# Gathers paced by GpSimd's own clearing, tile 1 prepared behind steps of layer 1, tiles 5 to 8 transposed as f32 and copied by DMA

## The chip, the cores and the metric

The kernel runs on the 8 cores of one Trainium2 chip. The batch of 2048 is split evenly: each core computes 256 samples, with no exchange between cores. The metric is the device time of one launch in microseconds, which is that of the slowest core.

## The reference

A recommendation model with a compressed interaction network (CIN) and a small MLP:

```
e  = stack(tbl_f[ids[:, f]] for f in 39 tables)        # e: [2048, 39, 16], f32
y0 = relu(einsum over pairs (u, v): W0[o, u*39+v] * e[b,u,d] * e[b,v,d] + b0)      # 128 outputs
next_hidden, direct0 = y0[:, :64], y0[:, 64:]
direct1 = relu(einsum over pairs (h, m): W1[o, h*39+m] * next_hidden[b,h,d] * e[b,m,d] + b1)  # 128
z  = sum over d of concat(direct0, direct1)            # 192 features a sample
h  = concat(z, dense_ctx)                              # 208
y  = relu(relu(h @ W_top1 + b) @ W_top2 + b) @ W_top3
```

## The kernel before

**Tiles.** A core's 256 samples are cut into nine tiles: two of 16 samples (tiles 0 and 1) and seven of 32 (tiles 2 to 8). A tile has (16 values of d) x (samples) columns: 256 or 512.

**Gathers.** GpSimd fetches embedding rows by indirect DMAs (L379). One gather fetches one row of 16 f32 for each of 128 partitions; the partitions hold four groups of ten features times 32 samples. Tile 0 and 1 take 5 gathers each, the others 10: 80 in all, numbered `at`. The first ten go without a wait. Each later one waits for a step of the compute: for `w_done` (TensorE has done a step's products) or `z_made` (VectorE has made a step's pair products), by the list `paces()`.

**Splitting and transposing ("preparing") a tile.** ScalarE (`round_part`, L568) and VectorE (`rests`, L727 and L731) split the f32 rows into three bf16 parts. VectorE transposes the parts (`transpose_parts`, L741; for a half tile L748, L751, L754) into `ep`. TensorE multiplies `ep` with selection matrices of zeros and ones, which puts f32 sums of the three parts into PSUM with features in the order wanted. `replicate_base(t)` (L407, L408) makes two such products: the "bent" rows, one factor of layer 0, and slot 0 of the rotations. `base_out(t)` (L584, ScalarE) copies both to `rots[t % 2]` in SBUF. `PREPARE[t]` says behind which step (tile round, position; -1 is ahead of the first) the three parts of this work stand: rests, transposes, base products.

**Rotations.** Pair products need the features in 20 rotated orders. For tile 0, and layer 0 of tiles 1 to 3, TensorE makes each by selection products (`replicate`, L417) in PSUM. For the rest, `copy_features(t)` (L590, L591) lets ScalarE's DMA queue write five copies of the 39 feature rows to a DRAM buffer `copies`. Then SP's queue, once both copies have landed (`copied`), reads seven runs of rotated rows back into `rots[t % 2]` (`rotations`, L347), each run behind the step of tile t - 2 that last used its place. So two tiles' rotations exist at a time.

**Steps.** Layer 0 has 7 chunks of up to 117 pairs in four steps, layer 1 has 20 chunks of 128 in ten steps. VectorE makes the pair products z of a step, two chunks at once (`pair_products`, L719), into one of eight buffers. TensorE multiplies z with the weights (`products`, L431), two steps behind. Round t holds layer 1 of tile t with the four layer-0 steps of tile t + 1 set in behind its sixth step (in round 3 behind its eighth, `LATE_ORDER`). Layer 1 of a tile needs `layer0_out` (L600, L605: ScalarE's relu of layer 0, written twice to `y2`). `layer1_out` (L612) and `sum_over_d` (L760, VectorE) finish a tile.

**Order on ScalarE.** One list at the end of its block: for t from 2 on, `prepare(t + 2)`, then for t of 4 or more `base_out(t + 2)` and its copies, then `layer0_out(t + 1)`, then for t under 4 `base_out(t + 2)` and its copies, then `layer1_out(t)`. Each engine runs its list in order, and a wait holds all behind it.

**MLP.** It runs for tiles 0 to 5 in round 7 and for the rest at the end.

## Time and profile before

| | |
|---|---|
| Median of 3 runs | 237.84 us (237.67 to 240.0) |
| The profiled execution | 239.25 us, span of its slowest core (core 3) 237.4 us |
| TensorE busy on core 3 | 219.7 us (93%), 633 instructions |
| VectorE busy | 160.4 us (68%) |
| ScalarE busy | 45.5 us (19%) |
| GpSimd busy | 93.5 us (39%), 93.3 of it in 80 gathers of 1166 ns in the mean |
| DMA | 44.33 MB, mean 187 GB/s |
| Chain that ended last | TensorE 74%, DMA 9%, VectorE 9% |

A launch is as long as its slowest core, so 237.4 us of span are what counts, and 1.85 us lie around it. The chain row says that TensorE's own instructions make up three quarters of what sets the end. All rows below are of the profiled execution and, but for the list of cores, of core 3.

### The profile page before, as it was taken

To read this page: it belongs to the slowest core of one execution; us is meant where nothing else is said; L and a number is where in the kernel's file an instruction comes from. 1 tells how busy PE (TensorE), PEld (TensorE's weight loads), DVE (VectorE), ACT (ScalarE), POOL (GpSimd) and SP (SyncE) were. 2 spreads that over 40 slices of the span, in tenths; PEclk is the share of its full clock that TensorE was granted. 3 is DMA by queue.
4 is the path that set the end of the run, shared out by engine and by line. 5 is a ranking of instruction groups with operands and counts; after the bars stand their busy time and mean duration, and the time that the engine had idled before them with its cause. 6 is when DMAs were issued, how large, how long until landed. Compare 5 with 4: busy or idle time off the path is not lost.

```text
span 237.4 us, 1924 instructions; the slowest of 8 cores (229.6 to 237.4 us)
## 1 busy us (share of the span) xinstructions
PE 219.7 (93%) x633; PEld 106.8 (45%) x633; DVE 160.4 (68%) x181; ACT 45.5 (19%) x85; POOL 93.5 (39%) x84
## 2 busy tenths in 40 slices
PE   0496999996999999999988999999999999999996
PEld 0144777652444434443433344434443663434444
DVE  3088468766748991959369999398929874199212
ACT  2024022123100510114113111211121310310011
POOL 3766465772735688777836982000000000000000
PEclk9999799999799999999999999999999999999999
DMA  5636693389949996993599899989919910000000
GB/s 141 158 77 172 143 218 90 71 179 260 345 139 266 284 328 202 250 360 92 136 294 375 214 291 343 317 220 339 326 27 360 390 59 0 0 0 3 0 0 0
DMA packets 27528, 44.33 MB, mean 187 GB/s; under 512 B 4004, under 2 KB 8729, under 8 KB 27518
## 3 DMA queue, kind: packets, MB, share of 16 engines
q1 hardware_dynamic: 22470, 40.18, 54.2%
q0 software_dynamic: 2560, 0.66, 5.2%
q10 hardware_dynamic: 2488, 3.37, 4.2%
q8 instruction: 5, 0.08, 0.1%
q14 instruction: 5, 0.04, 0.1%
HBM read 41.20 MB, written 3.00 MB: 186 GB/s over the span
## 4 chain that ended last, share of the span: by engine, by line
PE 74%; DMA 9%; DVE 9%; issue 4%; POOL 2%; ACT 1%; DVEq 0%
PE ps L431 66%; DMA rows<-tables,idx 5%; DVE z L719 4%; DMA rots<-copies 4%; PE ps L417 3%; POOL rows L379 2%; PE ps L469 1%; PE ps L453 1%; DVE feats L760 1%; PE ps L502 1%; ACT parts L568 1%; PE ps L407 1%; DVE wide L748 1%; PE ps L408 1%; PE ps L462 0%
## 5 line engine op out<-in xcount | busy, mean ns | idle before, releaser
L431 PE MATMUL ps<-z,w1s 128*128 128x512 f32 (+3 forms) x360 | 148.2, 559 | 0.7 <-DVE z L719 0.7
L379 POOL DMA_INDIRECT rows<-tables,idx x80 | 93.3, 1166 | 50.4 <-DVE z L719 32.4
L719 DVE TENSOR_TENSOR z<-rots,y 128x1024 f32<-128x1024 f32 (+1 forms) x80 | 87.6, 1150 | 23.5 <-ACT y L600 20.3
L431 PEld LDWEIGHTS ps<-z,w1s 128*128 128x128 f32 (+1 forms) x360 | 67.6, 194 | 73.3 <-issue 65.6
L431 PE MATMUL ps<-z,w0s 117*128 117x512 f32 (+1 forms) x126 | 51.6, 546 | 1.2 <-DVE z L719 1.2
L431 PEld LDWEIGHTS ps<-z,w0s 117*128 117x128 f32 x126 | 23.0, 189 | 23.8 <-issue 20.5
L719 DVE TENSOR_TENSOR z<-rots 117x1024 f32<-117x1024 f32 (+1 forms) x20 | 20.9, 1085 | 11.9 <-DMA rots<-copies 5.8
L600 ACT ACTIVATE y<-ps,bias 64x512 f32<-64x512 f32 (+1 forms) x18 | 11.4, 635 | 56.3 <-PE ps L431 56.0
L719 DVE TENSOR_TENSOR z<-ps,rots 117x512 f32<-117x512 f32 (+2 forms) x16 | 13.5, 856 | 9.4 <-PE ps L417 8.6
L584 ACT ACTIVATE rots<-ps 128x1024 f32<-128x1024 f32 (+2 forms) x9 | 8.2, 907 | 28.8 <-PE ps L408 27.4
L760 DVE TENSOR_REDUCE feats<-relus 128x64 f32<-128x1024 f32 (+1 forms) x8 | 13.5, 1682 | 0.0
L485 PE MATMUL ps<-top1b 128*128 128x512 bf16 x13 | 4.9, 539 | 9.3 <-DMA selb<-sel_bent 9.3
L612 ACT ACTIVATE relus<-ps,bias 128x512 f32<-128x512 f32 (+1 forms) x9 | 5.8, 642 | 34.2 <-PE ps L431 34.2
L417 PE MATMUL ps<-ep,sels 128*128 128x256 bf16 (+1 forms) x48 | 11.4, 317 | 0.7 <-DVE ep L754 0.5
L727 DVE TENSOR_TENSOR rest<-rows 128x160 f32<-128x160 f32 (+1 forms) x9 | 3.7, 409 | 10.7 <-DMA rows<-tables,idx 10.7
L568 ACT ACTIVATE parts<-rows 128x160 bf16<-128x160 bf16 x9 | 4.3, 478 | 29.1 <-DMA rows<-tables,idx 29.1
L719 DVE TENSOR_TENSOR z<-ps,y 128x512 f32<-128x512 f32 x10 | 6.7, 688 | 4.3 <-PE ps L417 4.3
L568 ACT ACTIVATE parts<-rest 128x160 bf16<-128x160 bf16 (+1 forms) x18 | 5.8, 337 | 16.6 <-DVE rest L727 16.5
L771 DVE TENSOR_REDUCE feats<-relus 64x32 f32<-64x512 f32 (+1 forms) x2 | 2.0, 1011 | 9.5 <-ACT relus L612 9.5
L417 PEld LDWEIGHTS ps<-ep,sels 128*128 128x128 bf16 x48 | 4.6, 101 | 6.9 <-issue 2.7
L485 PEld LDWEIGHTS ps<-top1b 128*128 128x128 bf16 x13 | 1.6, 129 | 11.6 <-issue 11.5
L407 PE MATMUL ps<-ep,selb 128*128 128x512 bf16 (+1 forms) x8 | 2.9, 367 | 3.9 <-DVE ep L741 2.1
(52 smaller groups left out, 54.5 us busy)
## 6 DMA issues: line engine op xcount, KB each, us to landing
rots<-copies SPq DMA_DIRECT2D x42, 768.0 KB, 11.7
rots<-copies SPq DMA_DIRECT2D x6, 384.0 KB, 7.1
copies<-rots ACTq DMA_DIRECT2D x7, 234.0 KB
rows<-tables,idx POOLq DMA_INDIRECT x80, 6.2
copies<-rots ACTq DMA_DIRECT2D x7, 156.0 KB
w1s<-w_all SPq DMA_DIRECT2D x1, 896.0 KB, 4.3
rots<-copies SPq DMA_DIRECT2D x7, 128.0 KB, 15.0
top<-wt SPq DMA_DIRECT2D x1, 512.0 KB
```

The costliest lines, as they stand in the source:

```text
L379: pool.indirect_dma_start(rows[:, t, j * D:(j + 1) * D], None, tables, bass.IndirectOffsetOnAxis(ap=idx[:, at:at + 1], axis=0))\
L407: nc.tensor.matmul(to[:, 0, 0:cols(t)], selb[:, :], ep_of(t), start=True, stop=True)
L417: last = nc.tensor.matmul(to[:, c, 0:cols(t)], sels[:, s, :], ep_of(t), start=True, stop=True)
L431: last = nc.tensor.matmul(acc(layer, t)[:, 0:cols(t)], weights, z[0:r, n % NZ, c, 0:cols(t)], start=first_step and c == 0, stop=final and ...
L485: nc.tensor.matmul(acc(0, 0), blanks[:, 0:128], blanks[:, 0:512], start=True, stop=True)
L568: made = nc.scalar.activation(to, src, ACT.Copy)
L584: nc.scalar.activation(rots[t % 2][:, 0:n, 0:cols(t)], base_bank(t)[:, 0:n, 0:cols(t)], ACT.Copy)\
L600: nc.scalar.activation(y2[half, t % 2, 0:w], acc(0, t)[0:H1, 0:w], ACT.Relu, bias=bias0[0:H1, :])\
L612: nc.scalar.activation(relus[:, t % 2, 0, 0:cols(t)], acc(1, t)[:, 0:cols(t)], ACT.Relu, bias=bias1[:, :])\
L719: nc.vector.tensor_tensor(z[0:r, n % NZ, 0:w, 0:c], operand, factor.unsqueeze(1).to_broadcast([r, w, c]), ALU.mult).then_inc(z_made, 1)
L727: nc.vector.tensor_tensor(rest(t, 1), rows_by_d(t), upper(t, 0), ALU.subtract).then_inc(rest1_made, 1)
L760: nc.vector.tensor_reduce(feats[:, :, STARTS[t]:STARTS[t + 1]], relus[:, t % 2, :, 0:cols(t)].rearrange("p l (d b) -> p l b d", d=D), mybi ...
```

## The change

The gathers from number 5 on wait no more for steps of the compute. In their place GpSimd clears an unused strip of 128 x 256 f32 ahead of each and waits for that clearing's end. Tile 1 is no longer prepared ahead of the first layer-1 step but behind steps 0, 1 and 4 of round 0; ScalarE does only its first rounding ahead of `layer0_out(0)`. Two clearings of `rots` move from ahead of round 0 to behind its steps 8 and 9. For tiles 5 to 8 (`DIRECT`) there are no bf16 parts, no base products and no `base_out`: VectorE transposes the f32 rows in one instruction (`turn`) into `turned`, and ScalarE's queue writes the five copies from there, one DMA for each of four groups of up to ten partitions (`copy_turned`). SP's queue then reads slot 0 and the bent rows from DRAM too: two more transfers ahead of the tile's first run. `copy_turned(t + 2)` stands ahead of `layer0_out(t + 1)` on ScalarE. Rows of tiles 5 to 8 are gathered into two buffers `wide_rows`, so tiles 7 and 8 wait for the transposes of tiles 5 and 6.

```diff
+DIRECT = 5
-PREPARE = {1: ((0, -1), (0, -1), (0, 1)), 2: ((1, 1), (1, 2), (1, 4)), 3: ((2, 0), (2, 1), (2, 2)),
-           4: ((2, 10), (2, 11), (2, 12)), 5: ((3, 8), (3, 9), (3, 11)), 6: ((4, 5), (4, 6), (4, 8))}
-PREPARE.update({k: ((k - 2, 3), (k - 2, 4), (k - 2, 6)) for k in range(7, NT)})
-AT_ONCE = GATHER_AT[2]
+PREPARE = {1: ((0, 0), (0, 1), (0, 4)), 2: ((1, 1), (1, 2), (1, 4)), 3: ((2, 0), (2, 1), (2, 2)),
+           4: ((2, 10), (2, 11), (2, 12)), 5: ((3, 9), None, None), 6: ((4, 6), None, None)}
+PREPARE.update({k: ((k - 2, 4), None, None) for k in range(7, NT)})
+AT_ONCE, STRIP = GATHERS[0], 256
...
         def rotations(t):
...
+                    if t >= DIRECT and j == 0:
+                        sp.dma_start(rot(t, 0, 1), copy_rows(t, first_copy_row(0), 128)).then_inc(rots_in(t, j)[0], 16)
+                        src = bass.AP(tensor=copies.tensor, offset=t * COPIES * F * COLS + bent_row * cols(t),
+                                      ap=[[STRIDE * cols(t), THIRDS], [cols(t), F], [1, cols(t)]])
+                        sp.dma_start(bent_of(t)[0:K0, :], src).then_inc(rots_in(t, j)[0], 16)
...
                 for j in range(GATHERS[t]):
                     at = GATHER_AT[t] + j
-                    k = at - AT_ONCE
-                    if 0 <= k < S0:
-                        pool.wait_ge(w_done, k + 1)
-                    elif k >= S0:
-                        pool.wait_ge(z_made, pace[k - S0] + 1)
-                    pool.indirect_dma_start(rows[:, t, j * D:(j + 1) * D], None, tables,
+                    if at >= AT_ONCE:
+                        nc.gpsimd.memset(strip[:, :], 0.0).then_inc(strip_cleared, 1)
+                        pool.wait_ge(strip_cleared, at - AT_ONCE + 1)
+                    if j == 0 and t >= DIRECT + 2:
+                        pool.wait_ge(ep_made, t - 1)
+                    pool.indirect_dma_start(row_of(t, j), None, tables,
...
+            def copy_turned(t):
+                act.wait_ge(ep_made, t + 1)
+                for g in range(GROUPS):
+                    lo, hi = PER_GROUP * g, min(PER_GROUP * (g + 1), F)
+                    src = turned[32 * g:32 * g + hi - lo, :].unsqueeze(1).to_broadcast([hi - lo, COPIES, COLS])
+                    to = bass.AP(tensor=copies.tensor, offset=(t * COPIES * F + lo) * COLS,
+                                 ap=[[COLS, hi - lo], [F * COLS, COPIES], [1, COLS]])
+                    act.dma_start(to, src).then_inc(copied[t % 2], 16)
...
             base_out(0)
-            prepare(1)
+            round_part(1, 0)
             act.wait_ge(biases_in, 16 * BIASES)
             layer0_out(0)
+            round_part(1, 1)
+            round_part(1, 2)
             base_out(1)
...
             for t in range(2, NT):
-                if t + 2 < NT:
+                if t + 2 < DIRECT:
                     prepare(t + 2)
...
-                if 4 <= t < NT - 2:
-                    base_out(t + 2)
-                    copy_features(t + 2)
+                if DIRECT <= t + 2 < NT:
+                    copy_turned(t + 2)
                 if t + 1 < NT:
                     layer0_out(t + 1)
-                if t < 4:
+                if t + 2 < DIRECT:
                     base_out(t + 2)
                     copy_features(t + 2)
...
+            def turn(t):
+                dve.wait_ge(gathered[t], 16 * GATHERS[t])
+                if t > DIRECT:
+                    dve.wait_ge(copied[(t - 1) % 2], copies_out(t - 1))
+                nc.vector.transpose(turned[:, :], wide_rows[:, t % 2, :].rearrange("p (j d) -> p d j", d=D))\
+                    .then_inc(ep_made, 1)
+
             def rests(t):
+                if t >= DIRECT:
+                    turn(t)
+                    return
...
-            for k in range(2):
-                nc.vector.memset(rots[k][H1:128, 1 + HALF_SLOT, :], 0.0)
...
+                    if t == 0 and p in (8, 9):
+                        nc.vector.memset(rots[p % 2][H1:128, 1 + HALF_SLOT, :], 0.0)
+                    if t == 1 and p in (10, 11):
+                        nc.vector.memset(wide_rows[:, p % 2, PER_GROUP * D:32 * D], 0.0)
```

## Rows read from the trace of the kernel before

**Rows 1.** List of cores: span of each, mean granted TensorE clock.

```profile
core 2: 229.6 us, clock 1.000
core 3: 237.4 us, clock 0.986
core 7: 236.4 us, clock 1.000
```

**Rows 2.** Windows: stretch, length, busy PE, PEld, DVE, ACT, POOL; clock, DMA share, GB/s.

```profile
18.00:27.00 9.00, 7.00 (x30) 4.91 (x29) 6.01 (x12) 2.63 (x6) 5.66 (x6) 0.81 0.54 132
104.00:130.00 26.00, 24.10 (x56) 9.85 (x55) 17.43 (x18) 7.88 (x12) 17.05 (x14) 1.00 0.77 235
...
18.80:19.42 0.62, 0.62 (x6) 0.40 (x3) 0.56 (x3) 0.26 (x1) 0.36 (x1) 1.00 0.62 243
19.80:21.30 1.50, 0.00 (x0) 0.00 (x0) 1.41 (x3) 1.39 (x3) 1.23 (x2) 1.00 0.79 321
...
130.00:228.00 98.00, 98.00 (x252) 44.24 (x251) 70.78 (x65) 15.42 (x30) 12.23 (x8) 1.00 0.56 177
```

**Rows 3.** Timeline, start of round 0: start, length, engine, line, tiles, [idle before, releaser].

```profile
19.78 0.96 ACT L600 ACTIVATE y<-ps,bias 64x256 f32<-64x256 f32 x2
...
21.47 0.28 PE L407 MATMUL ps<-ep,selb 128*128 128x256 bf16 x1 [1.79 <-DVE ep L754]
```

**Rows 4.** Chain of waits in order of time, 21 to 31 us: start, length, what.

```profile
21.33 0.70 DVE z L719
...
29.56 0.87 PE ps L431 x4
30.43 0.22 PE ps L417 x2
```

**Rows 5.** Timeline: gathers number 4, 9, 19, 29 and 49, counted from 0.

```profile
8.76 0.95 POOL L379 DMA_INDIRECT rows<-tables,idx  x1 [0.27 <-issue]
...
14.84 0.94 POOL L379 DMA_INDIRECT rows<-tables,idx  x1 [0.27 <-issue]
...
31.65 0.94 POOL L379 DMA_INDIRECT rows<-tables,idx  x1 [1.10 <-DVE z L719]
...
46.96 0.94 POOL L379 DMA_INDIRECT rows<-tables,idx  x1 [0.35 <-DVE z L719]
...
84.28 2.00 POOL L379 DMA_INDIRECT rows<-tables,idx  x1 [0.27 <-issue]
```

**Rows 6.** Timeline: a clearing by GpSimd and one by VectorE.

```profile
0.25 0.10 POOL L894 MEMSET const-float32-0.0<- 128x1 f32 x1 [0.25 <-issue]
...
2.04 0.27 DVE L777 MEMSET feats<- 128x256 f32 x1
```

**Rows 7.** Timeline: tile 3's rows landed, and its base products.

```profile
56.62 0.46 DVE L727 TENSOR_TENSOR rest<-rows 128x160 f32<-128x160 f32 x1 [1.75 <-DMA rows<-tables,idx]
...
59.34 0.38 PE L407 MATMUL ps<-ep,selb 128*128 128x512 bf16 x1 [2.12 <-DVE ep L741]
```

**Rows 8.** Timeline: tile 5 from its transpose to its first pair products.

```profile
97.88 0.71 DVE L741 STREAM_TRANSPOSE ep<-parts 128x512 bf16<-128x512 bf16 x1
...
108.82 0.31 ACTq L590 DMA_DIRECT2D copies<-rots  x1
...
113.43 3.28 SPq L347 DMA_DIRECT2D rots<-copies  x4
...
119.54 1.23 DVE L719 TENSOR_TENSOR z<-rots 117x1024 f32<-117x1024 f32 x1 [4.87 <-DMA rots<-copies]
```

**Rows 9.** Chain of waits: a base product of tile 8 (its fellow and tiles 5 to 7 alike).

```profile
168.43 0.22 PE ps L407
```

**Rows 10.** Timeline and DMA issues: tile 1's rotations, and the first use.

```profile
25.61 1.82 SPq L347 DMA_DIRECT2D rots<-copies  x3
...
36.18 1.28 DVE L719 TENSOR_TENSOR z<-rots,y 128x512 f32<-128x512 f32 x2
...
rots<-copies SPq DMA_DIRECT2D x6, 384.0 KB, 7.1
```

More of the change, by code:

```diff
@@ L101, in schedule @@
     return order
-def paces():
-    steps = schedule()
-    return [n for n in range(S0, len(steps)) if WIDTHS[steps[n][0]] == BT or n % 3 < 2]
 def in_psum(t, layer, i):
@@ L186, in dlrm_cin_program @@
         idx = sb("idx", [128, GATHER_AT[NT]], i32)
-        rows = sb("rows", [128, NT, PER_GROUP * D], f32)
+        rows = sb("rows", [128, DIRECT, PER_GROUP * D], f32)
+        wide_rows = sb("wide_rows", [128, 2, 32 * D], f32)
+        turned = sb("turned", [128, COLS], f32)
+        strip = sb("strip", [128, STRIP], f32)
         rest1 = sb("rest1", [128, D, PER_GROUP], f32)
@@ L246, in dlrm_cin_program @@
         zeroed = sem("zeroed")
+        strip_cleared = sem("strip_cleared")
         blanked = sem("blanked")
@@ L291, in bent_of, with copies_out, row_of @@
             return rots[t % 2][:, 0, 0:cols(t)]
-        def nth(t):
-            return t // 2 + t % 2
+        def copies_out(t):
+            return 16 * sum(GROUPS if k >= DIRECT else 2 for k in range(1, t + 1) if k % 2 == t % 2)
         def rots_in(t, j):
-            return run_sems[j][t % 2], 16 * sum(by_dma(k, j) for k in range(t % 2, t + 1, 2))
+            return run_sems[j][t % 2], 16 * sum(by_dma(k, j) + 2 * (j == 0 and k >= DIRECT) for k in range(t % 2, t + 1, 2))
+        def row_of(t, j):
+            return (wide_rows[:, t % 2, j * D:(j + 1) * D] if t >= DIRECT else rows[:, t, j * D:(j + 1) * D])
         def rows_by_d(t):
@@ L335, in _ @@
             sp.dma_start(w1s[:, FIRST_WEIGHTS:C1, :], w1_all[:, FIRST_WEIGHTS:C1, :]).then_inc(w1_in, 16)
+            bent_row = F - STRIDE * (THIRDS - 1)
             def rotations(t):
@@ L349, in _ @@
             for t in range(1, NT):
-                sp.wait_ge(copied[t % 2], 2 * 16 * nth(t))
+                sp.wait_ge(copied[t % 2], copies_out(t))
                 rotations(t)
@@ L368, in _ @@
         def _(pool):
-            pace = paces()
             pool.wait_ge(idx_made, 1)
@@ L441, in mlp_first @@
                     pe.wait_ge(feat0_last, 1)
-                    pe.wait_ge(base_made, NT)
+                    pe.wait_ge(base_made, DIRECT)
                     pe.wait_ge(s_made, run)
@@ L581, in base_out @@
                 if t >= 3:
-                    act.wait_ge(copied[t % 2], 2 * 16 * nth(t - 2))
+                    act.wait_ge(copied[t % 2], copies_out(t - 2))
                 n = 2 if t else 1
@@ L703, in pair_products @@
                         dve.wait_ge(y0_out, 3 * t + 2)
-                    else:
+                    elif t < DIRECT:
                         dve.wait_ge(base_made, t + 1)
```

## The prediction

> **What bounds the kernel now.** I read the spans of the cores first: the time is that of the slowest, and the eight differ by 7.8 us [rows 1]. TensorE is busy for 219.7 of 237.4 us on the slowest, core 3, and from 130 to 228 us it never stops there [rows 2]. So the price of an edit lies in TensorE's own instructions and in the few places where it stands still, and these I took from the windows, the timeline and the chain of waits. There are three. At the start TensorE has nothing until 21.47 us, because the part of VectorE ahead of the first layer-1 product is long [rows 3], and the clock then falls: the granted mean is 0.81 in 18 to 27 us, part of the stretch at 1.2 instead of 2.4 GHz [rows 2]. At 59.34 TensorE has stood 2.12 us, because tile 3's gathers landed at 56.62, some 9.7 us after the last was issued [rows 5, 7]. Between 104 and 130 us it misses 26.0 - 24.1 = 1.9 us [rows 2]: VectorE waits 4.87 us for tile 5's rotations, and those were issued only at 113.43, after the copy-out issued at 108.82, though its transpose was there at 97.88 [rows 8]. ScalarE's queue held it back: base_out(5) stood behind layer0_out(4).
>
> **Part 1, tiles 5 to 8 without base products.** Two products of 0.22 us go from TensorE for each of four tiles: 8 x 0.22 = 1.7 us [rows 9], all on a path where TensorE has no gap: -1.7. VectorE gives up two subtractions and a bf16 transpose and gets one f32 transpose of as many elements, about 0.7 us by the row of the bf16 one [rows 8]; with a strided read it may cost up to twice that. It is no bound here, so 0 either way. ScalarE gives up three roundings and base_out, and issues four copies instead of two; the later two cost under 1 us on its queue and stand ahead of layer0_out by several steps: 0.
>
> **Part 2, tile 5's copy goes ahead of layer0_out(4).** It can be issued right behind the transpose at about 98 us in place of 108.8. Rotations start up to 10 us earlier and VectorE waited 4.87: the wait goes, and with it the whole 1.9 us on core 3 [rows 2, 8]. For tiles 6 to 8 the copy moves up only by some 2 to 3 us, since base products and base_out fall away. Against that SP's queue gets two more transfers ahead of the first run, 256 and 234 KB a tile. The stretch 104 to 130 moved 235 GB/s at a DMA share of 0.77, so about 305 GB/s when full [rows 2]: 490 KB take 1.6 us, less than the lead. I take -1.9 and 0 for the rest; ends: 0 (something else holds the rotations) and -1.9, and for tiles 6 to 8 up to +1.5 if the lead isn't there.
> By the Trainium skill, page "SBUF — State Buffer", section on Door 1, the DMA rate depends on how many of 16 ports the partitions reach, and 10 partitions in each of four groups reach 6. An estimate from that page's 435 GB/s: 390 KB in 2.4 us rather than 0.9, 1.5 us more for each copy; the sum would stay, for tile 5's lead is larger, and no row here shows such a copy.
>
> **Part 3, the start.** Two clearings leave VectorE's path, and tile 1's splitting and transpose move behind steps 0 and 1 of layer 1. Layer 0's output for tile 0 starts at 19.78 and its two halves take 0.96 us, so the first product can start at 20.75 in place of 21.33: -0.6 [rows 3, 4]. But then VectorE has 0.56 us of subtractions behind step 0 and 1.5 us of transposition behind step 1 (now 18.80 to 19.42, and 1.41 us in 19.80 to 21.30 with a last tenth behind it) [rows 2]. A step of half a tile is 0.87 + 0.22 = 1.09 us of TensorE against 0.70 of VectorE [rows 4], so VectorE has 0.4 a step to give: of 2.06 about 1.6 come out as TensorE's wait. Net +1.0 on a core with full clock. On core 3 the first steps also ran partly at the low clock, which cost it some 1.8 us (0.19 of 9.0 us) [rows 2]; if the clock stays up, the net there is -0.8. I take +0.2; ends -0.8 and +1.7. Tile 1's base products come near 26.4 instead of 21.47 [rows 3], so its rotations are issued near 30 and not at 25.61, and the first is needed at 36.18; a run of 384 KB took 7.1 us to land as the median of six, which queue behind each other [rows 10]: just covered, up to +1 if not. The clearings now stand behind steps 8 and 9 of tile 0, in VectorE's gaps of 0.4 us: 0.
>
> **Part 4, the pace of the gathers,** the disputed one. Without a wait a gather comes every 1.21 us (0.94 and a gap of 0.27) [rows 5]. Now each of 75 has a clearing of 128x256 ahead and waits for its end. No row shows that clearing on GpSimd: the nearest are GpSimd's own of 128x1 in 0.10 us (below) and VectorE's of the same size in 0.27 [rows 6]. With no cost to the gap the pace is 1.21 + 0.10 = 1.31; with twice VectorE's time and a second gap it is 1.21 + 0.54 + 0.27 = 2.0. I take 0.27 to 0.31 and 0.06 for the handshake, 1.58, as VectorE's row has the size that counts. Before, the fifth gather started at 8.76, the 20th (last of tile 2) at 31.65 and the 30th (last of tile 3) at 46.96: 1.53 us apiece [rows 5]. At 1.58 they start at 32.5 and 48.3, and tile 1's last at 16.7 instead of 14.84; that lands near 19.2, before ScalarE turns to layer0_out at 19.78. So tile 1 costs 0, and tile 3 comes 1.3 us later at most; as its landing depends on rotations that run beside it, I charge +0.8. From tile 5 on the gathers are many microseconds ahead of their transposes even if VectorE's products stretch them as at 84.28 (2.00 us) [rows 5]; tile 8's wait for tile 6's transpose (about 120 us) leaves 40 us: 0.
> The stretched gathers show that VectorE's products of two SBUF inputs hold up GpSimd. By the Trainium skill, page "SBUF — State Buffer", section on the single rule, they do so only to a GpSimd instruction that reads SBUF, so the clearing would run free; no row here shows it.
>
> **Sum.** -1.7 - 1.9 + 0.2 + 0.8 = -2.6. The profiled execution took 239.25 us (span 237.4 and 1.85 around it), 1.4 above the median of 237.84; so 236.6 for it and 235.2 for the median. Core 7, 236.4 [rows 1], comes out near it: -1.7, +1.0, and its share of the same waits.
>
> **Rivals.**
> A (my forecast, 0.45): pace about 1.5 to 1.65, tile 3 still late, tile 5's wait gone: 235.2, own range 233.5 to 237.5.
> B (0.2): the clearing hides in the gap of 0.27, the pace is 1.3 to 1.45. The 30th gather then starts at 41 to 45, before tile 2's rotations crowd it (issued near 46), and TensorE's 2.12 us go too: -2.1 - 0.8 more, 232.3. For it: 0.10 us for a small clearing [rows 6]. Against: the wait for its end.
> C, slower (0.15): the pace is 1.75 or more. At 1.8 the 20th starts at 35.8 and the 30th at 53.8. Tile 2 then comes 4 us late to a VectorE that has no other work, and tile 3 adds some 2: +6 for the +0.8, 240.4; at 2.0 it is 244. It decides from 1.75 on, where tile 2's data passes 41 us. Against: it takes a clearing of twice VectorE's length.
> D (0.2): the start is worse than counted. TensorE's wait grows from 1.8 us in one piece to about 3.5 us in pieces between 19.7 and 25.3, a longer stretch of low clock follows as in 18 to 27 us now, or tile 1's rotations miss 36: +2 to +3, 237.5.
> That the change does less than it says (tile 5's rotations held by DMA traffic as before) lies between: 237.1, inside D's range.
>
> **Chances.** About 1%, 2.4 us, is what can be told from no change. Faster than 235.5: about 0.6 of A and all of B, and a little of D, 0.49. Slower than 240.2: C's upper part and a tail of D, 0.16. Within: 0.35. The range takes B's lower end and C's beginning: 231 to 240.6.
>
> **What would show it.** Right: no base products after tile 4; first rotations of tile 5 issued before 106 us and no TensorE gap in 104 to 130; gathers 1.5 to 1.65 us apart in the first 50 us; first layer-1 product near 20.8 with a gap of about a microsecond two steps later. Wrong: a clearing far from 0.3 us, tile 2's gathers landing after 41 us, a low clock beyond 30 us, or rotations of tiles 6 to 8 that VectorE waits for.

## The result, and the profile after

The changed kernel takes 242.19 us (median of 10 runs, 240.0 to 246.46) against 238.71 us for the kernel before (10 runs, 237.27 to 240.07): a ratio of 1.0125, 95% interval 1.0073 to 1.0177. A program on all 8 cores has a slower run now and then, whatever the kernel, so the ratio leaves those runs out, while the two medians are of all ten. The changed kernel is slower, by just over the 1% that can be told from no change, and it lies above the range of the prediction (231.0 to 240.6).

The profiled execution of the changed kernel took 243.1 us. The list of its cores, with span and mean granted clock, answers to [rows 1]:

```profile
core 1: 240.7 us, clock 0.972
core 2: 233.3 us, clock 1.000
core 5: 241.0 us, clock 0.986
core 7: 241.3 us, clock 0.979
```

Cores 1, 5 and 7 ran part of it at the low clock, so I read core 2, at full clock before and after: 229.6 us [rows 1] became 233.3. These are its windows, first before, then after (length, busy PE, PEld, DVE, ACT, POOL, granted clock, DMA share, GB/s):

```profile
18.00:27.00 9.00, 7.05 (x40) 5.30 (x39) 6.81 (x14) 2.83 (x7) 5.95 (x7) 1.00 0.50 132
39.00:48.00 9.00, 9.00 (x35) 5.38 (x34) 7.59 (x10) 1.02 (x1) 5.87 (x6) 1.00 0.42 129
104.00:130.00 26.00, 26.00 (x61) 11.09 (x61) 23.26 (x25) 6.31 (x12) 21.73 (x15) 1.00 0.82 269
160.00:180.00 20.00, 20.00 (x59) 9.79 (x58) 15.37 (x14) 4.01 (x7) 0.00 (x0) 1.00 0.78 276
```

```profile
18.00:27.00 9.00, 6.23 (x36) 4.43 (x35) 5.18 (x11) 2.82 (x7) 7.37 (x13) 1.00 0.41 107
39.00:48.00 9.00, 7.59 (x32) 4.89 (x31) 7.45 (x10) 2.65 (x5) 7.64 (x12) 1.00 0.42 106
104.00:130.00 26.00, 25.09 (x57) 9.94 (x55) 20.86 (x19) 3.22 (x5) 22.74 (x24) 1.00 0.82 240
160.00:180.00 20.00, 19.08 (x45) 7.91 (x43) 15.15 (x14) 2.47 (x4) 0.00 (x0) 1.00 0.93 300
```

After the change TensorE stands still in all four: 2.77, 1.41, 0.91 and 0.92 us. Before, it lost 1.95 us in the first window and nothing in the other three. So 4.1 us of idle were added and eight base products (1.7 us) went, which makes 2.4 of the 3.7 us; the other 1.3 us I have not placed. Two lines of the page after, behind one of the page before, carry the change (busy us, mean ns, then idle before and what ended most of it; a page is of the slowest core, core 3 before and core 7 after):

```profile
L719 DVE TENSOR_TENSOR z<-rots 117x1024 f32<-117x1024 f32 (+1 forms) x20 | 20.9, 1085 | 11.9 <-DMA rots<-copies 5.8
...
L739 DVE TENSOR_TENSOR z<-rots 117x1024 f32<-117x1024 f32 (+1 forms) x20 | 20.7, 1087 | 23.6 <-DMA rots<-copies 19.3
L384 POOL MEMSET strip<- 128x256 f32 x75 | 24.4, 325 | 0.1
```

VectorE's wait ahead of the layer-0 products of tiles 4 to 8 doubled: 23.6 us, 19.3 of it ended by rotations, where the page before has 11.9 and 5.8. The chain that ended last is TensorE for 51% (74% before) and DMA for 25% (9%). The timeline of core 2 at the start, at two gathers (20th and 30th), and where tile 2's rows are used (start, length, [idle before, releaser]) answers to [rows 3 to 5]:

```profile
20.13 0.96 ACT L619 ACTIVATE y<-ps,bias 64x256 f32<-64x256 f32 x2 [0.18 <-PE ps L441]
21.12 0.69 DVE L739 TENSOR_TENSOR z<-ps,y 128x512 f32<-128x512 f32 x1 [3.16 <-ACT y L619]
25.18 0.39 PE L427 MATMUL ps<-ep,sels 128*128 128x256 bf16 x2 [0.93 <-DVE z L739]
26.28 0.27 PE L417 MATMUL ps<-ep,selb 128*128 128x256 bf16 x1
...
32.55 0.95 POOL L389 DMA_INDIRECT rows<-tables,idx  x1 [0.27 <-POOL strip L384]
39.68 0.44 DVE L758 TENSOR_TENSOR rest<-rows 128x160 f32<-128x160 f32 x1 [2.71 <-DMA rows<-tables,idx]
...
48.34 0.95 POOL L389 DMA_INDIRECT rows<-tables,idx  x1 [0.27 <-POOL strip L384]
```

And tile 5 on core 2, from its transpose to its first product, answers to [rows 8]:

```profile
94.21 1.04 DVE L747 STREAM_TRANSPOSE turned<-wide_rows 128x512 f32<-128x512 f32 x1
95.28 2.07 ACTq L610 DMA_DIRECT2D copies<-turned  x4
105.70 0.33 SPq L350 DMA_DIRECT2D rots<-copies  x1
106.07 0.85 SPq L353 DMA_DIRECT2D rots<-copies  x1
106.97 10.52 SPq L356 DMA_DIRECT2D rots<-copies  x7
115.85 1.23 DVE L739 TENSOR_TENSOR z<-rots 117x1024 f32<-117x1024 f32 x1 [5.14 <-DMA rots<-copies]
```

Two things are to be seen. The copies go out right behind the transpose, as forecast, but SP passes its wait for them only 10.4 us later. And from there it takes another 10.2 us until VectorE has slot 0 (L350), the bent rows (L353) and the first run (L356), though these are issued within 1.3 us.

### The profile page after: what moved, and what is told of

It reads as the page before. It is cut to its first block, busy times and chain, and to the rows that moved or that the text cites. A ratio compares the mean times of both kernels' runs of the same rounds, so it can differ in the third digit from the quotient of the medians.

```text
span 241.3 us, 1958 instructions; the slowest of 8 cores (231.7 to 241.3 us)
## 1 busy us (share of the span) xinstructions
PE 220.0 (91%) x625; PEld 106.4 (44%) x625; DVE 159.7 (66%) x175; ACT 37.4 (16%) x69; POOL 122.8 (51%) x159
## 2 busy tenths in 40 slices
DMA packets 28636, 46.34 MB, mean 192 GB/s; under 512 B 4132, under 2 KB 8857, under 8 KB 28626
## 4 chain that ended last, share of the span: by engine, by line
PE 51%; DMA 25%; issue 8%; SPq 6%; DVE 6%; ACTq 2%; ACT 1%; DVEq 0%; another core or an unknown queue 0%
PE ps L441 40%; DMA rots<-copies 13%; DMA copies<-turned 6%; PE ps L427 5%; SPq L369 4%; DVE z L739 4%; DMA copies<-rots 3%; DMA selb<-sel_bent 3%; PE ps L495 2%; ACTq L610 1%; SPq L353 1%; PE ps L479 1%; PE ps L463 1%; DVE turned L747 1%; PE ps L512 1%
## 5 line engine op out<-in xcount | busy, mean ns | idle before, releaser
L389 POOL DMA_INDIRECT wide_rows<-tables,idx x40 | 57.8, 1444 | 12.9 <-POOL strip L384 8.7
L441 PE MATMUL ps<-z,w0s 117*128 117x512 f32 (+1 forms) x126 | 53.1, 562 | 2.2 <-DVE z L739 2.2
L389 POOL DMA_INDIRECT rows<-tables,idx x40 | 40.4, 1010 | 13.9 <-issue 5.4
L739 DVE TENSOR_TENSOR z<-rots 117x1024 f32<-117x1024 f32 (+1 forms) x20 | 20.7, 1087 | 23.6 <-DMA rots<-copies 19.3
L441 PEld LDWEIGHTS ps<-z,w0s 117*128 117x128 f32 x126 | 23.6, 194 | 26.7 <-issue 24.3
L619 ACT ACTIVATE y<-ps,bias 64x512 f32<-64x512 f32 (+1 forms) x18 | 11.4, 634 | 100.7 <-PE ps L441 97.9
L384 POOL MEMSET strip<- 128x256 f32 x75 | 24.4, 325 | 0.1
L739 DVE TENSOR_TENSOR z<-ps,y 128x512 f32<-128x512 f32 x10 | 6.9, 690 | 11.4 <-ACT y L619 5.4
L427 PEld LDWEIGHTS ps<-ep,sels 128*128 128x128 bf16 x48 | 4.1, 102 | 14.7 <-issue 10.0
L758 DVE TENSOR_TENSOR rest<-rows 128x160 f32<-128x160 f32 (+1 forms) x5 | 1.9, 377 | 7.7 <-DMA rows<-tables,idx 7.7
L594 ACT ACTIVATE rots<-ps 128x1024 f32<-128x1024 f32 (+2 forms) x5 | 4.1, 811 | 12.6 <-remote 7.4
L624 ACT ACTIVATE relus<-ps,bias 64x512 f32<-64x512 f32 (+1 forms) x9 | 5.7, 635 | 0.2
```

The lines of the kernel that those rows point to most:

```text
L384: nc.gpsimd.memset(strip[:, :], 0.0).then_inc(strip_cleared, 1)
L389: pool.indirect_dma_start(row_of(t, j), None, tables, bass.IndirectOffsetOnAxis(ap=idx[:, at:at + 1], axis=0))\
L427: last = nc.tensor.matmul(to[:, c, 0:cols(t)], sels[:, s, :], ep_of(t), start=True, stop=True)
L441: last = nc.tensor.matmul(acc(layer, t)[:, 0:cols(t)], weights, z[0:r, n % NZ, c, 0:cols(t)], start=first_step and c == 0, stop=final and ...
L594: nc.scalar.activation(rots[t % 2][:, 0:n, 0:cols(t)], base_bank(t)[:, 0:n, 0:cols(t)], ACT.Copy)\
L619: nc.scalar.activation(y2[half, t % 2, 0:w], acc(0, t)[0:H1, 0:w], ACT.Relu, bias=bias0[0:H1, :])\
```

## The experiments

In all, 18 kernels ran. Ratios are to runs of the kernel before, taken with them on the same chip; intervals are 95%.

### The three parts, each alone

The direct way of tiles 5 to 8, the new start and the new pace are each put alone on the kernel before, and start and pace together.

```diff
 direct_only: the change with PREPARE[1], prepare(1), the two clearings
              and the pace (paces(), AT_ONCE = GATHER_AT[2]) as before
 start_only:  before with
-PREPARE = {1: ((0, -1), (0, -1), (0, 1)),
+PREPARE = {1: ((0, 0), (0, 1), (0, 4)),
+                    if t == 0 and p in (8, 9):
+                        nc.vector.memset(rots[p % 2][H1:128, 1 + HALF_SLOT, :], 0.0)
 pace_only:   before with
+                    if at >= AT_ONCE:
+                        nc.gpsimd.memset(strip[:, :], 0.0).then_inc(strip_cleared, 1)
+                        pool.wait_ge(strip_cleared, at - AT_ONCE + 1)
```

> The kernel before with only the new way for tiles 5 to 8 (f32 transpose, copies by four narrow DMAs, no base products, two more transfers ahead of the first run). Theory D: rotations of tiles 5 to 8 land late, VectorE waits 5 to 8 us for them in rounds 4 and 6, TensorE loses 1 to 3 us in 115 to 126 and in 165 to 172, and this eats the 1.7 us of the base products: +0.5 to +2 us against before. Theory P: the waits are absorbed and the 1.7 us are won: 236.5 to 237.5.

> The kernel before with only tile 1's preparation moved behind steps 0, 1 and 4 of layer 1 (and the two clearings of rots moved). Theory P (the pace and the start together make tile 2 late): the start alone costs 0.5 to 1.5 us, because TensorE waits about 1 us two steps into layer 1, and tile 1's rotations are issued near 30 instead of 25.6 us, so that they still run when tile 2's last gather is issued at 31 and delay it: tile 2's rows land near 39 to 40 instead of 37 to 38.5. Theory D (only the direct transposes of tiles 5 to 8 cost): within 0.5 us of before. Time 238 to 240 by P, 238.5 by D.

> The kernel before with only the gathers' pace changed: a clearing of 128x256 ahead of each from number 5 on. Theory P: gathers 1.55 us apart, the last of tile 2 starts near 32 and the last of tile 3 near 47.5; with tile 1's rotations early as before, tile 2's rows land near 38 to 39 and the cost is 0 to 1 us. Theory D: no change. A third reading (pace alone is to blame): tile 2's rows land past 40 as in the changed kernel and it costs 2 us or more.

> The changed kernel with tiles 5 to 8 as before (start and pace changed, direct way taken out). Theory P: tile 2's rows land at 39.5 to 42 us, TensorE stands 1.5 to 3 us in 39 to 43 and its clock falls on some cores: +1.5 to +3 us against before, most of the loss. Theory D: within 1 us of before.

| kernel | us | ratio | interval |
|---|---|---|---|
| direct_only | 242.12 | 1.0113 | 1.0051 to 1.0176 |
| start_only | 238.2 | 0.9978 | 0.9945 to 1.001 |
| pace_only | 239.0 | 0.9984 | 0.9944 to 1.0023 |
| start_pace | 240.31 | 1.0054 | 1.0015 to 1.0094 |

The direct way carries the loss. Alone, start and pace cost nothing that can be told from zero, and together half a per cent, so they meet somewhere.

### Inside the direct way

One or both of the loads that SP gained are left out. In direct_no_bent the factors of tiles 5 to 8 are then those of an earlier tile; in direct_no_extra slot 0 is stale too.

```diff
 direct_no_bent, in rotations(t) of direct_only
-                        sp.dma_start(bent_of(t)[0:K0, :], src).then_inc(rots_in(t, j)[0], 16)
 direct_no_extra, besides
-                        sp.dma_start(rot(t, 0, 1), copy_rows(t, first_copy_row(0), 128)).then_inc(rots_in(t, j)[0], 16)
```

> As direct_only, but the transfer of the bent rows (234 KB, read in three groups of 39) of tiles 5 to 8 is left out, so layer 0 of those tiles uses stale factors. Theory L (the two added loads delay the first run far beyond their 1.6 us of bandwidth): from the issue of tile 5's first run to VectorE's first product 8 to 10 us instead of 11.6 to 12.4, and the time falls by 0.5 to 1.5 us against direct_only. Theory N (the narrow copies are what costs): no change, 241 to 242.

> As direct_only, but both added loads (slot 0 and the bent rows, 490 KB a tile) are left out for tiles 5 to 8, so those rows are stale. Theory L: the issue of tile 5's first run to VectorE's first product takes 5 to 6 us as before, the waits in rounds 4 to 7 nearly vanish and the time is 236 to 238, below the kernel before by the base products. Theory N: the copies still land late (8 to 10 us), tile 7's wait stays above 4 us, 240 to 241.

They took 235.17 us, 0.9912 (0.9875 to 0.9949), and 235.2 us, 0.9874 (0.9835 to 0.9913). Slot 0, 256 KB in 128 rows, costs 0.4%, which the intervals do not tell from nothing. The bent rows, 234 KB, cost 2.0% (1.0113 against 0.9912), or 4.8 us. So the bytes are not the price. Core 0 shows it, first direct_only, then direct_no_bent:

```profile
98.55 2.08 ACTq L618 DMA_DIRECT2D copies<-turned  x4
108.82 0.33 SPq L356 DMA_DIRECT2D rots<-copies  x1
109.19 0.85 SPq L359 DMA_DIRECT2D rots<-copies  x1
121.26 1.22 DVE L745 TENSOR_TENSOR z<-rots 117x1024 f32<-117x1024 f32 x1 [8.55 <-DMA rots<-copies]
```

```profile
96.14 1.88 ACTq L615 DMA_DIRECT2D copies<-turned  x4
105.64 0.33 SPq L356 DMA_DIRECT2D rots<-copies  x1
106.02 6.78 SPq L359 DMA_DIRECT2D rots<-copies  x7
111.45 1.23 DVE L742 TENSOR_TENSOR z<-rots 117x1024 f32<-117x1024 f32 x1 [0.97 <-DMA rots<-copies]
```

From the issue of slot 0 to tile 5's first product it is 12.4 us with the bent rows and 5.8 without. Core 0 shows the widest gap; the medians of the eight cores, below, are 11.4 and 7.0. Two more kernels put one suspect at a time on the kernel before: the four narrow copies (here from base's rows), and the two loads.

```diff
 narrow_copies, in copy_features(t) of before, for t >= 5
+                    for g in range(GROUPS):
+                        lo, hi = PER_GROUP * g, min(PER_GROUP * (g + 1), F)
+                        src = base[lo:hi, :].unsqueeze(1).to_broadcast([hi - lo, COPIES, COLS])
...
 extra_loads, in rotations(t) of before, for t >= 5 and j == 0:
+    the loads of slot 0 and of the bent rows as in the change
```

> The kernel before, with the copies of tiles 5 to 8 made by four DMAs from 10 partitions each, five times over, in place of two from 117 and 78 partitions (same contents). Theory N: copies land 2 us or more later than before (tile 5: over 5 us from issue, was 3), rotations follow, +1 to +2 us. Theory L: within 0.5 us of before; tile 5's copies land within 4 us.

> The kernel before, with the two added loads (slot 0 and bent rows, 490 KB) ahead of the first run of tiles 5 to 8; they write what ScalarE wrote there already. Theory L: VectorE's first product of tile 5 comes 9 to 12 us behind the issue instead of 5.2 to 6.1, TensorE waits 2 to 5 us more in 112 to 126, +2 to +4 us. Theory N and my prediction's 1.6 us: +1.6 to +2 us there at most, since this copy is issued late; 240 to 241.

The narrow copies cost 240.31 us, 1.0151 (1.0058 to 1.0243). Only three of its runs count for the ratio, so its size is loose. On core 0 SP gets past its wait 5.3 us behind the first issue, where the kernel before needs 3.0 (104.84 to 107.86). First the kernel before, then narrow_copies:

```profile
107.86 7.09 SPq L347 DMA_DIRECT2D rots<-copies  x7
```

```profile
105.13 2.71 ACTq L597 DMA_DIRECT2D copies<-rots  x4
110.42 6.24 SPq L348 DMA_DIRECT2D rots<-copies  x7
```

Two things are longer there. ScalarE needs 2.71 us to issue four transfers, where two took 0.73. And the same 195 packets of 2 KB run for 4.1 us instead of 1.9, at 157 ns each in the mean instead of 97; in their first 0.75 us they move 87 GB/s instead of 262. The other seven cores agree: 85 to 87 GB/s against 180 to 284.

The two loads on the kernel before took 245.66 to 284.39 us with no comparable ratio. From SP's first issue to tile 5's first product it is 10.7 us there as the median of the eight cores, against 5.9 in the kernel before. The direction fits, the size of the longest runs stays unexplained.

### The shape of the bent transfer

The first theory was that the order of the rows costs: one transfer of three groups, each of 39 rows. It is tried as three transfers of 39 rows (direct_bent3, also on the whole change and on before with both loads) and as one of 117 rows that follow each other, which reads other rows than the factors need (direct_bent_flat).

```diff
 direct_bent3, in rotations(t) of direct_only
-                        src = bass.AP(tensor=copies.tensor, offset=t * COPIES * F * COLS + bent_row * cols(t),
-                                      ap=[[STRIDE * cols(t), THIRDS], [cols(t), F], [1, cols(t)]])
-                        sp.dma_start(bent_of(t)[0:K0, :], src).then_inc(rots_in(t, j)[0], 16)
+                        for third in range(THIRDS):
+                            sp.dma_start(bent_of(t)[third * F:(third + 1) * F, :],
+                                         copy_rows(t, bent_row + third * STRIDE, F)).then_inc(rots_in(t, j)[0], 16)
 direct_bent_flat
+                        sp.dma_start(bent_of(t)[0:K0, :], copy_rows(t, bent_row, K0)).then_inc(rots_in(t, j)[0], 16)
```

> The direct way of tiles 5 to 8 alone (start and pace as before), where the 117 bent rows of each tile come by three transfers of 39 rows (one for each third) in place of one transfer with the thirds as an outer dimension. Same rows, same 234 KB, two more issues a tile on SP. Theory S (the shape of that one transfer is what costs: it moved slowly, and the runs queue behind it): VectorE's wait at the first product of tile 5 falls on core 0 from 8.55 us to under 2, TensorE has no gap over 0.5 us in 114 to 126, and the time is 235 to 236.5, a ratio near 0.99, as without the rows. Rival W (the bytes, or 117 destination rows, or one more transfer ahead of the runs): the wait stays at 5 to 9 us and the time at 241 to 243, ratio 1.01.

> The direct way alone, its one bent transfer reads 117 rows that follow each other in DRAM in place of three groups of 39, so it reads other rows than the factors need: same bytes, same 117 destination rows, one transfer. Theory S: as the version with three transfers, 235 to 236.5, the wait of tile 5's first product under 2 us on core 0. Rival W (bytes, or 117 rows): 241 to 243. If it is slow while three transfers of 39 are fast, it is the 117 destination rows and not the outer dimension.

> The whole change, with the bent rows of tiles 5 to 8 by three transfers of 39 rows. Theory S with the start and pace found to cost +0.5% together: the changed kernel's 242.2 less the 3% that the bent transfer costs, 235.5 to 237.5, ratio 0.99 to 1.0, and the idle of TensorE in 114 to 126 and 165 to 174 us goes while that in 39 to 45 stays. Rival W: 241 to 243, nothing gone.

> The kernel before, which computes slot 0 and the bent rows of tiles 5 to 8 from base products, loads both from the copies as well (same contents, ahead of the first run), the bent rows by three transfers of 39 rows. The same with one bent transfer took 246 to 284 us. Theory S: 238.5 to 240, ratio 1.0 to 1.01, tile 5's first product waits under 4.5 us on core 0. Rival W: again over 245.

They took 239.98 us, 1.0018 (0.9974 to 1.0063); 241.36, 1.0062 (0.9995 to 1.0129); 241.51, 1.0064 (1.0011 to 1.0118); and 242.67, 1.013 (1.0079 to 1.0181). Three transfers give back about half of the 2.0%. The one of 117 rows gives back a quarter, but its interval takes in both no gain and the half. So neither text was right as it stood: the shape counts, and something is left over. On the kernel before, three transfers bring tile 5's first product from 10.7 to 8.1 us behind the issue. Then it was asked whether the rows are slow by themselves or only wait behind the runs that SP issues right after them on the same DMA engines. SP holds those runs back:

```diff
 direct_hold (direct_only, k = 1) and direct_bent3_hold2 (direct_bent3, k = 2)
+                    if t >= DIRECT and j == k:
+                        sp.wait_ge(*rots_in(t, 0))
```

> The direct way alone with its one bent transfer, but for tiles 5 to 8 SP issues the second to seventh run only when slot 0, the bent rows and the first run have landed. Theory Q (the bent rows are not slow by themselves, they share the DMA engines with the runs issued behind them and so land late): tile 5's first product on core 0 starts within 6 us of the issue of slot 0 (it was 12.4 us: 108.82 to 121.26), its wait falls from 8.55 us to under 4; the held runs may cost some of it back, so 237 to 241 in all. Rival R (the transfer is slow by itself): the product still starts 9 us or more behind the issue, the runs come later still, and the time is over 244.

> The direct way alone with three bent transfers, and SP issues the third to seventh run of tiles 5 to 8 only when slot 0, the bent rows and the first run have landed, so that one run keeps the DMA engines busy meanwhile. Theory Q: tiles 5 and 7 wait less than in the version without the hold (core 5 stood 8.07 us at tile 7), the slowest core loses its stops at 165 to 170 us, 236 to 238.5, ratio 0.985 to 1.0. Rival R, or a hold that leaves the DMA engines idle: 240 or more.

Held, the one transfer gives 247.84 us, 1.04 (1.0335 to 1.0466). The waiting theory (Q) falls as the main cause: the first product still starts 9.5 us behind the issue. The timeline and two windows of core 0:

```profile
104.51 0.33 SPq L358 DMA_DIRECT2D rots<-copies  x1
104.88 0.85 SPq L361 DMA_DIRECT2D rots<-copies  x1
113.97 1.23 DVE L747 TENSOR_TENSOR z<-rots 117x1024 f32<-117x1024 f32 x1 [4.15 <-DMA rots<-copies]
```

```profile
110.50:113.50 3.00, 3.00 (x8) 1.33 (x7) 0.00 (x0) 0.00 (x0) 2.15 (x3) 1.00 0.46 81
113.50:115.00 1.50, 1.50 (x5) 0.57 (x3) 1.03 (x1) 0.00 (x0) 0.95 (x1) 1.00 0.07 6
```

Slot 0 and the run are in by 110.5 us. What is left moves at an even 81 GB/s for 3 us, and then nothing but gathers moves. Without the bent rows the same core moves 373 GB/s from 108 to 111 us. The packet records of the trace say why. In those 3 us there are 104 packets of 2 KB on SP's queue, nearly all of the 117 bent rows, at 71 of the 81 GB/s. They take 88 ns each: 9.16 us of packet time in 3 us, so 3.05 of 16 DMA engines are at work on them on the mean (nearly all the rest of the share of 0.46 is GpSimd's gathers). Such counts over half microseconds in which one kind of transfer runs alone give:

| transfer | outermost rows or groups | DMA engines at work |
|---|---|---|
| bent rows, one transfer | 3 groups (source), 117 rows (destination) | 3.0 to 3.2 |
| copy-out of before, core 0 | 117 rows | 12.9 to 13.3 |
| narrow copies on before, core 0 | 10 rows | 8.6 to 9.7 |

By the Trainium skill, page "DMA: Bandwidth & Descriptors", section "Why a DMA increments its semaphore by 16 and not by 1", a transfer runs on the largest number of engines, at most 16, that divides the outermost dimension of source and destination alike. For 3 and 117 that is 3, for 117 and for 39 it is 13, for 10 it is 10, for 128 it is 16. The three counts above agree. By that rule one transfer of 117 rows and three of 39 have 13 engines each. The pages of the profile bear this out by their count of packets under 512 B, of which a transfer adds as many as the rule gives it engines: 4056 without the two loads, 4120 with slot 0 (64 more for four transfers, 16 each), 4132 with the one bent transfer as well (12 more, 3 each), 4172 where it has 117 rows in sequence (52 more, 13 each) and 4276 with three of 39 rows (156 more for twelve, 13 each).

The narrow copies are another matter. Ten engines instead of 13 would make them 1.3 times as long, and on core 0 they ran 2.2 times as long (4.1 against 1.9 us). The rest lies in the longer packets and the later issues, and no run separates those.

The time from the issue of the first load to tile 5's first product, median of the eight cores, puts all versions of the direct way in order:

| bent rows | engines by that rule | us |
|---|---|---|
| left out | none | 7.0 |
| three transfers, runs held from the third on | 13 | 8.1 |
| one of 117 rows in sequence | 13 | 8.1 |
| three transfers | 13 | 8.6 |
| one of three groups, runs held from the second on | 3 | 9.7 |
| one of three groups | 3 | 11.4 |
| the changed kernel | 3 | 10.6 |

So of the 4.4 us that the one transfer costs, 2.7 are there with the runs held back, and 1.7 appear when the runs share its three engines. Theory Q is right for that smaller part. With thirteen engines and the later runs held (direct_bent3_hold2) the direct way takes 236.36 us, 0.9909 (0.9875 to 0.9944), as much as without any bent rows (0.9912).

### Start and pace together

In start_pace tile 2 comes late: its last gather leaves at 32.3 us, when tile 1's rotations, issued at 29.7 and not at 25.61 [rows 10], fill the queues. The pace alone does part of this: on core 0 of pace_only tile 2's rows are used at 39.40 us (37.85 in the kernel before), and TensorE misses 1.53 us up to 48:

```profile
39.40 0.45 DVE L727 TENSOR_TENSOR rest<-rows 128x160 f32<-128x160 f32 x1 [2.79 <-DMA rows<-tables,idx]
...
39.00:48.00 9.00, 7.47 (x30) 4.73 (x30) 7.44 (x10) 2.65 (x5) 7.64 (x11) 1.00 0.30 56
```

TensorE's idle time in us, median of the eight cores, shows how the two parts meet:

| kernel | 18 to 27 us | 36 to 48 us (tile 2) | 48 to 66 us (tile 3) |
|---|---|---|---|
| before | 2.2 | 0.0 | 0.7 |
| start_only | 2.7 | 0.0 | 0.5 |
| pace_only | 2.0 | 0.9 | 1.7 |
| start_pace | 2.8 | 2.8 | 0.0 |

With the pace alone the loss is shared by tiles 2 and 3, with both parts all of it falls on tile 2. That pace_only is no slower all the same is not explained. Next the gathers are moved ahead, by a smaller clearing or by a later beginning of the clearings.

```diff
-AT_ONCE, STRIP = GATHERS[0], 256
+AT_ONCE, STRIP = GATHERS[0], 128        (start_pace_128; pace_only_128 without the new start)
+AT_ONCE, STRIP = GATHER_AT[2], 256      (start_pace_ten)
```

> The kernel before with the new start and the new pace of the gathers (together 1.0054), but each clearing is of 128x128 instead of 128x256. The clearing then takes about 0.19 us by the mean of 0.325 and nothing at size zero plus a fixed part, the gathers come every 1.4 us, and the 20th is issued near 29.8 us and not at 32.5. Theory I (tile 2's last gathers land among tile 1's rotations, issued at 29.7 to 31 us): tile 2's rests start by 38 us without a wait of over 2 us, TensorE's 2 to 3 us of idle in 39 to 45 shrink to under 1, ratio 0.99 to 1.0. Rival V (the cost is VectorE's or ScalarE's order at the start): idle and ratio stay at 1.005.

> The kernel before with the new start and the new pace, but the first ten gathers (tiles 0 and 1) go without a clearing, as they did before, and only the rest are paced by 128x256. The 20th gather then comes 5 x 0.34 = 1.7 us earlier, near 30.8 us in place of 32.5. Theory I (tile 2's last gathers land among tile 1's rotations): tile 2's rests start 1.5 to 3 us earlier (by 39.5 us), TensorE's idle in 39 to 45 us falls from 2 to 3 us to about 1, ratio 0.997 to 1.002. Rival V (the start's order of VectorE and ScalarE costs it): nothing changes, 1.005.

> The kernel before with only the new pace, each clearing 128x128, gathers every 1.44 us. With the new start too, three cores of one die took 282 to 316 us, the others 230 to 233. If the pace does that, some cores are again over 270 us; if it needs the new start, all are at 229 to 238.

On core 6, in the die that stayed quiet, first start_pace and then start_pace_ten, tile 2's rows and the window 39 to 45 us:

```profile
40.72 0.45 DVE L729 TENSOR_TENSOR rest<-rows 128x160 f32<-128x160 f32 x1 [3.74 <-DMA rows<-tables,idx]
...
39.00:45.00 6.00, 3.53 (x16) 2.47 (x16) 3.77 (x7) 2.65 (x5) 5.18 (x8) 1.00 0.48 141
```

```profile
37.72 0.43 DVE L729 TENSOR_TENSOR rest<-rows 128x160 f32<-128x160 f32 x1
...
39.00:45.00 6.00, 6.00 (x30) 4.72 (x29) 4.43 (x7) 1.40 (x2) 5.17 (x8) 1.00 0.82 232
```

The wait of 3.74 us is gone and with it TensorE's 2.47 us. Cores 4 to 7 of both versions with the new start have tile 2's rows by 36.5 to 37.7 us and at most 0.05 us of idle in that window. That supports theory I. The ratio could not, for a thing neither text expected: die 0 broke down. start_pace_128 took 318.46 us (8 runs, 313.62 to 322.2), pace_only_128 317.67 and start_pace_ten 264.0 (251.13 to 278.75). The list of cores of start_pace_128:

```profile
core 1: 287.6 us, clock 0.905
core 2: 282.1 us, clock 0.915
core 3: 316.2 us, clock 0.854
core 5: 230.1 us, clock 1.000
```

On its core 3 VectorE and ScalarE wait for work that is long done. ScalarE copies tile 1's base only here, though the base product ended at 37.80 us; the releaser is not one that the profile knows:

```profile
37.53 0.27 PE L408 MATMUL ps<-ep,sels 128*128 128x256 bf16 x1
53.30 0.60 ACT L584 ACTIVATE rots<-ps 128x512 f32<-128x512 f32 x1 [20.81 <-remote]
```

DMA moves 12 GB/s from 24 to 56 us. From 82 to 124 us it is 6 GB/s; at 124 us the gathers end, and from there to 160 us it is 223. GpSimd keeps its 1.44 us a gather all the time. In each of the 19 runs of the three versions cores 1 and 3 were the two slowest. With gathers 1.55 us apart from the sixth on (the changed kernel, pace_only, start_pace, and the mended change below on the same chip) it does not happen. So it takes the earlier gathers and not the new start. Why waits are released so late, and why on these cores, is open.

### The change, mended

```diff
 after_bent3_hold2: the whole change, three bent transfers,
                    the runs held from the third on
```

> The whole change, with the bent rows of tiles 5 to 8 by three transfers of 39 rows and the third to seventh run of those tiles held until slot 0, the bent rows and the first run have landed. If the parts add: 0.9909 for the mended direct way and +0.5% for start and pace together give a ratio of 0.996, 237.5 us, with TensorE's idle of 2 to 3 us in 39 to 45 us still there and none over 1 us in 114 to 126. Rival (the parts meet again later, or three transfers help only where tile 2 is in time): 240 and more, ratio over 1.005.

It took 237.24 us, 0.9948 (0.9908 to 0.9988): near the expected 0.996, and half a per cent faster than the kernel before. On core 0 its windows are:

```profile
39.00:45.00 6.00, 2.87 (x10) 2.08 (x9) 3.02 (x6) 1.62 (x4) 5.18 (x8) 0.86 0.58 173
104.00:130.00 26.00, 26.00 (x61) 11.19 (x60) 20.66 (x19) 4.78 (x7) 22.60 (x26) 1.00 0.93 280
160.00:180.00 20.00, 20.00 (x48) 8.73 (x46) 14.84 (x14) 2.05 (x3) 0.00 (x0) 1.00 0.94 271
```

On this core the idle behind tile 5 and tile 7 is gone, the 3.1 us behind tile 2 stand. The best version that computes the right result is direct_bent3_hold2, without the new start and pace.

## Why the prediction was wrong

It was wrong: 235.2 forecast, 242.2 measured, and no rival held it for the right reason. Rival C spans the number (240.4 at a pace of 1.8, 244 at 2.0), but the pace was 1.55. The case behind the rivals, tile 5's rotations held by DMA traffic as before, did come in part, but it was forecast at only 237.1.

**The step that failed is the price of the two added loads in part 2.** They were priced by their bytes, 490 KB at 305 GB/s, 1.6 us, "less than the lead". That rate belongs to transfers on all or nearly all engines. The 234 KB of bent rows run on three, at 71 GB/s, and VectorE's first product comes 4.4 us later for them. In the time it is +4.8 us (1.0113 against 0.9912) where I had 0. The row that could have warned is the window's own 305 GB/s: it says nothing of a transfer with three groups outermost, and the bound for it should have been a sixteenth for each group, 3/16 of 305, or 57 GB/s and 4.2 us.

**The lead was not there either.** Tile 5's copy went out behind the transpose as forecast, at 99.0 us on core 3 (about 98 forecast) and at 95.3 on core 2, but there SP passed its wait only at 105.7. Tile 4's rotations are in the way: by core 2's packet records SP's queue keeps 10 to 16 DMA engines at work from 89 to 103 us, and the packets of the copy run from 99.4 to 105.3. It is the same without the bent rows (96.14 to 105.64 on core 0). Where up to 10 us were forecast, core 3 starts tile 5's rotations at 108.4 in place of 113.43 [rows 8], 5 us earlier, and core 2 at 105.7 in place of 106.5, 0.8 earlier. On the kernel before, the copies of ten rows land in 5.3 us where 117 rows need 3.0, and cost 1.5% (0.6 to 2.4) by themselves. The estimate of 1.5 us more by the Trainium skill, page "SBUF — State Buffer", section on Door 1, was near this 2.3. The trace doesn't contradict it: the packets are slower one by one, 157 ns against 97, which the count of engines, 10 against 13, does not explain. It doesn't prove it either, as four issues in place of two add up to 2.0 us by themselves.

**Part 1 and the rest of part 2** were worth -3.6 in the forecast. The direct way without the added loads gives 0.9874, -3.0 us. ScalarE's four issues took 2.1 us on core 2 and 2.5 on core 3, where two took 0.7 and 0.8, so the later two cost 1.3 to 1.7 and not under 1. The f32 transpose takes 1.04 us, between the 0.7 and the "twice" of the text, and bounds nothing. Base products are gone after tile 4.

**Part 3** went as worked out: 21.12 for the first product (20.75 forecast), a gap of 0.93 us two steps later, tile 1's base at 26.28 (26.4), rotations at 29.7 (30). Alone it is 0.9978 (-1.3 to +0.2 us by the interval), so +0.2 is at its edge.

**Part 4** was sized right: clearing 0.325 us, gathers every 1.55 us (1.58), the 20th at 32.55 (32.5), the 30th at 48.34 (48.3). That the clearing is not held up beside VectorE's products shows in 75 clearings of 325 ns with 0.1 us of waiting, while the gathers of tiles 5 to 8 average 1444 ns. By the Trainium skill, page "SBUF — State Buffer", section "Who interferes with whom", a VectorE instruction with two SBUF inputs does not hold up a GpSimd instruction that only writes SBUF; the trace agrees. The +0.8 was put on tile 3. With the pace alone tile 3 does cost 1.0 us more idle (0.7 to 1.7), and tile 2, which was put at nothing, 0.9. In the changed kernel it is tile 2 that comes late, by the pace and by rotations of tile 1 that part 3 had moved: 1.4 to 2.5 us of TensorE on the cores read here. The two parts together are +0.54%, +1.3 us, near my +1.0, but that is luck: it comes by a meeting that the sum of separate parts could not have, as the time of each alone is neutral.

**Rival B**, a pace of 1.3 to 1.45 us, did not come in the changed kernel. Where the smaller clearing made it 1.44 us, cores 4 to 7 had tile 2 in time and took 230 to 233 us in start_pace_128, but the kernel took 318 us, from cores that stood still. No rival had that.

## What to carry to other kernels

Price a transfer by the engines that it can use and not by its bytes: look at the outermost dimension of both its sides, and if it is 3 or 10, cut or reorder the transfer before anything else. Count its issues and look at how long its packets take, too. An operand assembled from several loads is there when the slowest has landed, so ask of each load what is issued right behind it on the same queue. Test two edits together as well as apart when one moves a transfer later and the other sets when the next ones leave.

## What the runs showed that was not expected

- One transfer of 234 KB went at 71 GB/s on three DMA engines; those of 117 rows use 13, those of 10 rows about 10.
- Four copies of ten rows each began at 87 GB/s where two of 117 and 78 rows began at 180 to 284, with nothing else but gathers on the DMA engines: their packets took 157 ns in place of 97 in the mean.
- Holding transfers back helps or hurts by where it is done: behind the first run with the slow load it cost 2.9% (1.0113 to 1.04), behind the second with the cut load it came to 0.9909 from 1.0018 (the two were not measured side by side).
- With gathers every 1.44 us instead of 1.55, or with ten instead of five of them ahead of the pacing, cores 1 and 3 took 248 to 320 us in every run, while cores 4 to 7 took 230 to 237.
